# The pairs' stage: scores in four banks, TensorE three chunks ahead

**Trace summary.** One profiled execution on the slowest core, in us unless ns is written; L12 is line 12 of the kernel. 1 busy time (PEld: TensorE's weight loads), 2 busy tenths in 40 slices (PEclk: granted clock), 3 DMA queues, 4 the chain that ended last, 5 costly groups with the idle time before them and its releaser, 6 DMA issues. The chain is left out here.

```text
span 4085.5 us, 73576 instructions
## 1 busy us (share of the span) xinstructions
PE 3877.0 (95%) x25994; PEld 1549.9 (38%) x25994; DVE 2983.7 (73%) x5637; ACT 2725.9 (67%) x5185; POOL 258.4 (6%) x361
## 2 busy tenths in 40 slices
PE   8985998888899999999999999999999999999988
PEld 5653665556322222222222222222222222224655
DVE  3249444336898999989999999999899899962415
ACT  1234212103539999999999999999999999995301
POOL 0001000101710000000000000000000000000000
PEclk9998999889869999999999999999999999999989
DMA  3000002831510110101101101101101011000681
GB/s 99 0 0 0 0 0 113 315 149 48 159 25 5 30 30 9 30 13 26 30 5 30 34 5 30 32 7 30 26 13 30 6 32 31 5 9 15 235 332 42
DMA packets 93976, 207.40 MB, mean 51 GB/s; under 512 B 22024, under 2 KB 49896, under 8 KB 90776
## 3 DMA queue, kind: packets, MB, share of 16 engines
q1 hardware_dynamic: 93720, 203.76, 16.0%
HBM read 172.87 MB, written 25.95 MB: 49 GB/s over the span
## 5 line engine op out<-in xcount | busy, mean ns | idle before, releaser
L1634 ACT ACTIVATE pb<-ps 128x512 f32<-128x512 f32 x4096 | 2127.4, 607 | 129.5 <-PE ps L1813 113.4
L1875 DVE TENSOR_REDUCE mp<-ps 128x1 f32<-128x512 f32 x2976 | 1907.0, 686 | 215.9 <-PE ps L1746 195.0
L1813 PE MATMUL ps<-q_high,k_high 64*128 64x512 bf16 x4096 | 1287.0, 379 | 0.0
L1808 PE MATMUL ps<-q_rest,k_rest 35*128 35x512 bf16 x4096 | 1225.7, 379 | 0.0
L1746 PE MATMUL ps<-k_high,q_high 64*128 64x512 bf16 x3472 | 1206.0, 380 | 0.4 <-ACT raised L1621 0.2
L1766 PE MATMUL ps<-pb,vst 128*32 128x512 f32 x8200 | 1092.1, 605 | 0.5 <-ACT pb L1634 0.5
L1808 PEld LDWEIGHTS ps<-q_rest,k_rest 35*128 35x128 bf16 x4096 | 305.3, 93 | 992.4 <-ACT pb L1634 839.3
L1746 PEld LDWEIGHTS ps<-k_high,q_high 64*128 64x128 bf16 x3472 | 324.5, 93 | 460.4 <-DVE mp L1875 291.6
L1813 PEld LDWEIGHTS ps<-q_high,k_high 64*128 64x128 bf16 x4096 | 383.2, 95 | 108.2 <-issue 0.3
L1621 ACT ACTIVATE raised<-ps 128x512 f32<-128x512 f32 x496 | 295.2, 595 | 140.7 <-PE ps L1746 140.7
L1873 DVE CUSTOM_DVE_ANT_0 raised<-ps,raised 128x512 f32<-128x512 f32 x496 | 340.4, 686 | 25.9 <-ACT raised L1621 6.3
(11 more groups left out here) (340 smaller groups left out, 2784.9 us busy)
## 6 DMA issues: line engine op xcount, KB each, us to landing
ring<-in_e_W SPq DMA_DIRECT2D x12, 2048.0 KB, 21.7
ring_again<-in_e_W SPq DMA_DIRECT2D x12, 2048.0 KB, 21.9
k_high<-qk_parts SPq DMA_DIRECT2D x60, 256.0 KB, 4.0
ring<-in_e_Wg SPq DMA_DIRECT2D x6, 2048.0 KB, 23.6
qk_parts<-part SPq DMA_DIRECT2D x32, 384.0 KB, 2.7
ring_again<-in_e_Wg SPq DMA_DIRECT2D x6, 2048.0 KB, 23.7
k_rest<-qk_parts SPq DMA_DIRECT2D x64, 128.0 KB, 4.6
invb<-inverse_sums SPq DMA_DIRECT2D x32, 256.0 KB
```

The costliest lines, as they stand in the source:

```text
L1634: nc.scalar.activation(pb[:, (4 * kt + j) % PRING, :], ps[:, SC + j, :], ACT.Exp).then_inc(sem("exp_done"), 1)
L1808: nc.tensor.matmul(ps[:, SC + j, :], k_rest[r:r + LOW_ROWS, b, keys], q_rest[r:r + LOW_ROWS, b, queries], start=True, stop=False)
L1813: nc.tensor.matmul(ps[:, SC + j, :], k_high[r:r + ROW_TILE, b, keys], q_high[r:r + ROW_TILE, b, queries], start=False, stop=True).then_inc ...
L1875: nc.vector.tensor_reduce(most, scored, AX.X, ALU.max).then_inc(sem("slot_used"), 1)
```

**Starting point.**

| what | us |
|---|---|
| median of 3 runs | 4087.8 |
| lowest and highest | 4085.33, 4089.84 |
| the profiled execution's own time | 4087.27 |
| its span in the profile | 4085.5 |
| TensorE matmuls busy | 3877.0 (95%) |
| VectorE busy | 2983.7 (73%) |
| ScalarE busy | 2725.9 (67%) |
| prT copies, first visit: first and last start | 900.1, 966.9 |
| prT copies, second visit: first and last start | 4009.9, 4076.1 |

**Task.**

```python
x = x + 0.5 * _L1_ffn_ref(_layernorm(x), ...)      # twice
# in it, after the 16 slots o are made:
#   out = _mha(x, o, o, c_Wq, c_bq, c_Wk, c_bk, c_Wv, c_bv, c_Wo, c_bo)
qh = (q @ Wq + bq).reshape(Bq, Lq, H, dh)          # H = 16 heads, dh = 16
kh = (k @ Wk + bk).reshape(Bq, -1, H, dh)          # 16 slots
vh = (v @ Wv + bv).reshape(Bq, -1, H, dh)
scores = jnp.einsum('bqhd,bkhd->bhqk', qh, kh) / jnp.asarray(np.sqrt(dh), q.dtype)
attn = jax.nn.softmax(scores, axis=-1)
out = jnp.einsum('bhqk,bkhd->bqhd', attn, vh).reshape(Bq, Lq, Dm)
return out @ Wo + bo
```

**Change tried.** Scores get four banks in place of two: a chunk of even number goes to banks 0 and 1, one of odd number to banks 2 and 3, and VectorE reads the pair of its chunk. Scores of chunk n wait for the subtraction of chunk n - 2 instead of n - 1. TensorE makes the scores of three chunks ahead of the first step, and a step n is then: turns of n, scores of n + 3 where there is such a chunk, values of n. The amount of work of every engine stays as it was.

```diff
--- before.py
+++ after.py
@@ -18,6 +18,7 @@
 CH = 512
 NCH = T // CH
 TPC = CH // P
+LEAD = 3
 F = 1024
 KF = F // P
 H = 16
@@ -1124,7 +1125,7 @@
             mxh = sb("mxh", [P, TPC * H], stack=s6)
             smh = sb("smh", [P, TPC * H], stack=s6)
             flat = [pr[:, par, :, :, :].rearrange("p t h s -> p (t h) s") for par in range(2)]
-            sbank = ps[:, 2:4, :].rearrange("p b (t s) -> p (b t) s", s=E)
+            sbank = [ps[:, 2 * par:2 * par + 2, :].rearrange("p b (t s) -> p (b t) s", s=E) for par in range(2)]
 
             def steps_of(engine, step):
 
@@ -1172,17 +1173,16 @@
                 def _(pe):
                     def score(n):
                         pe.wait_ge(sem(f"xT_loaded{n // 2}"), 16 * (inst + 1))
-                        pe.wait_ge(sem("x_shifted"), n8 + n)
+                        if n > 1:
+                            pe.wait_ge(sem("x_shifted"), n8 + n - 1)
                         for t in range(TPC):
-                            o = ps[:, 2 + t // 2, (t % 2) * PAIRS:(t % 2 + 1) * PAIRS]
+                            o = ps[:, 2 * (n % 2) + t // 2, (t % 2) * PAIRS:(t % 2 + 1) * PAIRS]
                             for k in range(KD):
                                 nc.tensor.matmul(o, xT[n][:, k, t * P:(t + 1) * P], xq[:, k, :], start=(k == 0), stop=False)
                             i = nc.tensor.matmul(o, ones[:, :], xb3[:, :], start=False, stop=True)
                         i.then_inc(sem("x_scored"), 1)
 
-                    def step(n, par, tail):
-                        if not tail:
-                            score(n + 2)
+                    def step(n, par):
                         pe.wait_ge(sem("pr_ready"), n8 + n + 1)
                         pe.wait_ge(sem("prT_ready"), n8 + n)
                         for t in range(TPC):
@@ -1190,6 +1190,8 @@
                                 i = nc.tensor.transpose(ps[:, 4 + t // 2, (t % 2) * 2 * P + c * P:(t % 2) * 2 * P + (c + 1) * P],
                                                         pr[:, par, t, 8 * c:8 * c + 8, :].rearrange("p h s -> p (h s)"), ident[:, :])
                         i.then_inc(sem("pr_turned"), 1)
+                        if n + LEAD < NCH:
+                            score(n + LEAD)
                         pe.wait_ge(sem("prT_ready"), n8 + n + 1)
                         pe.wait_ge(sem("xx_updated"), n8 + n)
                         for t in range(TPC):
@@ -1200,10 +1202,10 @@
 
                     keep_busy(4, 8)
                     pe.wait_ge(sem("xb_loaded"), 16 * SPLITS * (inst + 1))
-                    score(0)
-                    score(1)
+                    for n in range(LEAD):
+                        score(n)
                     for n in range(NCH):
-                        step(n, n % 2, n >= NCH - 2)
+                        step(n, n % 2)
 
                 @block.vector
                 def _(dve):
@@ -1213,9 +1215,9 @@
                     def shift(n, par):
                         dve.wait_ge(sem("x_scored"), n8 + n + 1)
                         dve.wait_ge(sem("x_shifted"), n8 + n)
-                        nc.vector.tensor_reduce(mxh[:, :], sbank, AX.X, ALU.max).then_inc(sem("x_max"), 1)
+                        nc.vector.tensor_reduce(mxh[:, :], sbank[par], AX.X, ALU.max).then_inc(sem("x_max"), 1)
                         dve.wait_ge(sem("x_max"), n8 + n + 1)
-                        nc.vector.tensor_tensor(flat[par], sbank, mxh[:, :, None].to_broadcast([P, TPC * H, E]), ALU.subtract).then_inc(sem("x_shifted"), 1)
+                        nc.vector.tensor_tensor(flat[par], sbank[par], mxh[:, :, None].to_broadcast([P, TPC * H, E]), ALU.subtract).then_inc(sem("x_shifted"), 1)
 
                     def update(n):
```

**Forecast.** TensorE was taken to set the pace in the steady part; 2 x (5.5 + 9.8) - 2.7 = 28 us saved at best, taken as 26 for small new gaps, giving 4062 us, range 4057 to 4071.

**After the run.** The kernel now needs 0.63% less time.

The changed kernel took 4061.97 us (median of 4, 4059.13 to 4063.68) against 4087.94 us before (4 runs): ratio 0.9937, 95% interval [0.9922, 0.9952], that is 26 us or 0.63% faster. The engines did the same work; in the first lines of the page the span is 25 us shorter, and TensorE is busy 7.8 us less (3877.0 us before) with the same number of matmuls.

The account below looks back on a forecast made before the run.

Parts of the forecast that it names:

- The start: Head of each visit: 5.4 us of pauses and 5.1 us of lower clock saved, less 0.7 us: 9.8 us gained.
- a new wait: Head of each visit: with four banks chunk 0 waits about 0.7 us for VectorE.
- The steady part: Chunks 3 to 7: scores fill TensorE's 1.1 us idle gap during ScalarE's copy, five steps, 5.5 us a visit.
- The loop of VectorE in the first visit: Steady steps: VectorE's loop of about 8.9 us just fits against TensorE's 9.65 us.
- The tails: Last steps: VectorE's update no longer hides under scores; costs 0.3 us in second visit, 2.4 us with statistics in first.
- 2 us held back for small gaps: Whole kernel: sum of 28 us at best, taken as 26 for small new gaps.
- The way to a slower kernel: Five steady steps, both visits: lower clock makes 9.65 us some 17, about 70 us lost, 4130 us; chance of slower 0.02.

**Why the prediction was right, and where it was not.**

The forecast was 4062 us and the kernel took 4061.97; that close a hit is luck in part, as errors cancel: in the traces the starts gave 2.2 us less than forecast, the steady parts 1.7 us more, the ends of the stage took 2.8 us more, and 2 us had been held back. In what follows a step of TensorE is made of scores, turns (the transposes of the weights) and values, and the stage is visited twice. **The main cause of the gain is the start of each visit.** With four score banks alone the kernel took 4070.42 us against 4090.05 us (ratio 0.9949), some 20 of the 26 us, and in the traces of the whole change the two starts gave 17.4 of the 24.9 us between the spans. With the changed order and lead but the old waits at the start it took 4081.28 us against 4088.03 us (0.9982), 7 us less: what the order gives in the steps, less what it costs at the end.

- *The start: 9.8 us a visit, from two pauses of 2.7 us, 5.1 us of lower clock, less 0.7 us of a new wait.* Right: from warm-up to the first turns 28.8 us became 19.3 us in the second visit, 9.6 us saved, with a pause of 0.52 us left. The clock's part was 4.7 us and not 5.1: the scores of chunks 1 and 2 had taken 8.2 and 6.7 us, and take 5.1 us each at the higher clock. In the first visit 7.9 us was saved, since there the warm-up matmuls themselves took 5.38 us instead of 3.69 in the profiled execution; the same happened in three of the four visits of the kernels that keep the old waits and order and only put matmuls into the pauses, whose code up to there is that of before, so it isn't the change's. That half of the gain is the clock was tested in the old kernel: with the two waits kept and 5 matmuls put into each pause the granted clock stayed at 1.00, the start was 4.7 us shorter once slower warm-up matmuls are left out, and the time fell from 4088.03 to 4081.42 us (0.9981), though not one wait was removed.
- *The steady part: the copy of the turned weights hidden in five steps, 5.5 us a visit.* Right, a little under-sized: 5.9 and 6.8 us. From turns to turns it takes 9.41 us, not the 9.65 reckoned, as each piece that follows another without a pause between starts sooner than when it is timed by itself (values 3.65 instead of 3.72, turns 0.87 instead of 1.04).
- *The loop of VectorE in the first visit, about 8.9 us, just fits.* It does not quite: with the statistics, VectorE's updates there start at 909.29, 918.77, 928.38 and 938.21 us, and less its waits for TensorE (0.27, none and 0.62 us) that is 9.2 to 9.6 us a step, where TensorE needs 9.41. One step has TensorE wait 0.23 us for it. The cost is below 1 us: these five steps took 47.8 us in the first visit and 47.1 in the second.
- *The tails: 0.3 us given back in the second visit, 2.4 us in the first.* The first number holds (0.3). The second is the step that failed: 5.2 us were lost. The wait was seen and about rightly sized: TensorE's pauses for VectorE ahead of turns 6 and 7 grew from 1.2 to 3.8 us, by 2.6 us. What it does to the clock was put at nothing, and that was another 2.9 us (pieces that follow each other sooner gave 0.3 back): TensorE idles 3.82 us ahead of turns 6, the granted clock falls to 0.55 to 0.60, and the next values take 6.58 us instead of 3.72. It came out the same with the old waits at the start put back (3.82 and 6.47 us). With three chunks' statistics moved behind the last normalisation this pause was 0.97 us, the values took 3.72 us and the tail 18.5 us.
- *2 us held back for small gaps.* No such gaps in the second visit's steady steps; this reserve paid for part of the tail.
- *The way to a slower kernel: a denser start brings a lower clock later, through the steady steps, 4130 us.* It did not come: in the chain of the second visit every values piece takes 3.65 us, and TensorE has no pause there. With the same order but scores only two chunks ahead TensorE pauses about 1.9 us in every step, the clock does fall in most of them, and the kernel took 4108.28 us (1.0045 of before). So a lower clock through the steady steps was real for a neighbour of this kernel, but there it came behind pauses, and not from a denser start.

The Trainium skill, "TensorE: Matmul & The Clock Gate", section "What's actually happening", says that the lower clock is the default and that activity lifts it, and warns that the number of slow matmuls varies from run to run. The traces agree with both: pauses filled with matmuls whose result nobody reads kept it up (1.00), and the same 16 warm-up matmuls took 3.69, 5.38 or 6.49 us. Its section "HAM oscillation — how this bites in real kernels" describes a clock that falls in every turn of a loop in which TensorE waits some 3 to 5 us for a DMA. The kernel with scores two chunks ahead behaves in that way with shorter waits, for VectorE, of 1.9 us: 13.1 to 13.5 us in the ten steps of twelve where the clock fell, and 11.5 to 11.6 us in the two where it did not.

**What to carry to other kernels.**

A pause of TensorE costs more than its length where the clock falls behind it: here two pauses of 2.7 us cost 10.1 us (5.4 of pause, 4.7 of slower scores), one of 3.8 us cost 6.7. Count both when a pause is removed and when a reordering makes a new one, and look for the latter at the end of a stage, where there is no more work to cover another engine's queue. A new order inside a step needs its lead reckoned with it, that is how many chunks ahead the scores run: the same order was 0.6% faster with a lead of three and 0.45% slower with two. And a filler is sized by its measured time, or it costs what it gives.

**What the runs showed of the hardware.**

- The granted clock fell behind pauses of 2.67 us (kernel before, both visits, and again in both with the old waits put back) and in most steps that had one of 1.9 us (scores two chunks ahead); it never fell in the steady steps of the kernel before, with one of 1.11 us in 10.75 us.
- It is not certain per pause. In the second visit's tail, two pauses of 1.1 us, with 1.1 us of turns between them, stand ahead of the values of chunk 6: these took 3.72 us in the changed kernel and 5.30 us in the one with the old waits at the start, whose instructions there are the same. With pauses of 0.71 and 1.11 us in that place they took 3.72 us in the kernel before and 5.40 us in the one with 11 matmuls put into the pauses at the start. These two, and warm-up matmuls that took 5.38 or 6.49 us instead of 3.69, are worth 1.6 to 2.8 us each, and are likely part of the spread of some 5 us between runs of one kernel; that was not tested. The warm-up matmuls stand behind the same pause of 3.18 us in all sixteen visits of the eight traces, and took longer than 3.69 us in seven of them.
